# A two-layer image block on eight cores: TensorE waits for each half of an activation where it reads it, second weights awaited between two hidden tiles, copies placed anew, a mean row by one transposition

## The chip, the cores and the metric

The kernel runs on the 8 cores of one Trainium2 chip, one image per core, and the cores exchange nothing. A time is that of the slowest core in device microseconds. "The profile" is one execution taken by the hardware profiler and shown for its slowest core, core 5. A **mixture** below is one of the two expert stages, **0** the first and **1** the second.

## The reference, cut to what is computed

```python
x = x + L0_conv(ln_c(x), ...)               # deformable attention, 8 heads, 16 sampled positions
t = to_tokens(x)                            # 256 tokens of 128 channels in each image
t = t + L0_ffn(ln_t(t), ...)                # mixture 0
x = x + L1_conv(ln_c(from_tokens(t)), ...)  # channel stage, below
t = to_tokens(x)
t = t + L1_ffn(ln_t(t), ...)                # mixture 1

def ffn(x):                                 # 8 experts, the best two of each token count
    for e in range(8):
        h = gelu(x @ w1[e] + b1[e])         # 128 -> 512
        out = out + comb[:, e:e + 1] * (h @ w2[e] + b2[e])   # 512 -> 128

def L1_conv(x):                             # channel stage
    d, e = max(x, pixels), mean(x, pixels)
    y = softmax(d[:, None] * d[None, :] + e[:, None] * e[None, :])
    return broadcast(alpha * (d @ y) + beta * (e @ y))
```

All eight experts are computed for all tokens; `comb` is zero for the six that a token does not use.

## The kernel before

The five engines run programs written out by hand and meet in semaphores. Each product of the mixtures is made of three, so that rounded operands give enough precision: an operand is split into a high part (rounded) and a low part (the rest), and `three` (L444) adds high x high, weights' low x high, and weights' high x low.

**Units.** The 512 hidden rows of 8 experts are 32 tiles of 128. A mixture works through 17 units: 15 of two tiles and two of one. The unit's number is u, and an expert has two units of two tiles (the last has units 14, 15 and 16). For each unit TensorE does `hidden(u)` (L459), 6 products of 128x256 into a bank `pH`; ScalarE applies gelu in place (L651); the high part `hh` is a copy by ScalarE (L660) or VectorE (L895), as the strings `UNIT_HI` say, letter a or d, one per unit, one string per mixture; VectorE subtracts to get the low part `hl` (L897); and TensorE does `output(u)` (L487), 6 products into `pY`. TensorE's order is output(k), hidden(k + 4), and so on. Before the first product of output(k) it waits for `lo_done`, the low part of unit k, and where an expert begins also for the second weights' low part (`piece_ready`, L491) and for the bank `pY` (`prod_done`).

**Weights.** Each expert's weights come as two pieces: piece 2e holds its first weights, 2e + 1 its second. ScalarE copies the high part `wh` of the first ten pieces (L579, `HI_PIECES` says how many at each point), GpSimd's DMAs write the others; the low part `wl` is a subtraction by VectorE (L713) or GpSimd (L961).

**Token weights.** TensorE spreads `comb` over 128 rows by transpositions (L525), two experts at a time, and ScalarE copies them to `cb` (L645) after the unit that `CB_AT` names. In mixture 1 this holds for two experts only; the other six rows go through DRAM: TensorE turns `comb` (L532), ScalarE copies it to `comb_t` (L679), SyncE writes it out and reads it back spread over the partitions. VectorE then forms `prod` (L911) of each expert, which GpSimd adds to `acc` (L986).

**Channel stage.** Between the mixtures TensorE forms the mean of each channel as a column (L425), transposes the image (L427), forms the mean of each channel as a row with every partition holding it (L429), and, when VectorE has the maximum of each channel (L807), turns that column into such a row (L432). ScalarE copies the mean column to `de` (L624) and multiplies the row by it (`mean_part`, L627). VectorE adds the maximum's part (`scores_c`, L811), on which the softmax and the rest hang. `keep_clock` (L338) issues products of zeros.

Of the kernel before, what the change touches and what calls it, by code (L numbers as in the profile page):

```python
# [22 lines left out]
P = 128  # L23
CORES, SIDE = 8, 16
PIX = SIDE * SIDE
TT = PIX // P
# [22 lines left out]
for _name, _n in (("wq", P), ("ident", P), ("group", HEADS), ("w_off1", 1), ("b_off1", 1),  # L49
# [21 lines left out]

HI_PIECES = dict(dist=2, samples=2, x1t=3, xh=1, cb=2)
LO_PIECES = dict(samples=1, kv=1, sim=1, norm1=1, resid=1)
# [5 lines left out]
LEAD = 4  # L79
TAIL_AT = 11  # L80

SPREAD_AT = ([1, 1, 4, 6], [1])
CB_AT = ([3, 3, 7, 9], [3])
TURNED_AT = 1
# [3 lines left out]
UNIT_HI = ("aaadaaaaaddadaaaa",  # L88
           "aaaadadaddadadaaa")
UNIT_HI_ON = [{"a": "act", "d": "dve"}[letter] for letter in "".join(UNIT_HI)]  # L90
# [14 lines left out]
def metaformer(nc, x, xt, params, weights_in, out):  # L105
    ctx = ExitStack()
    with ctx:
# [224 lines left out]
        def _(pe):  # L332
# [79 lines left out]
            def channels():  # L412
# [13 lines left out]
                for t in range(TT):  # L426
                    transpose(tile(pB, t), xn[:, t], ident).then_inc(xnc_mm, 1)  # L427
                for t in range(TT):
                    last = mm(pH[2][:, 0:P], per_pixel[:].to_broadcast([P, P]), xn[:, t], start=t == 0, stop=t == TT - 1)  # L429
                last.then_inc(mean_row_mm, 1)  # L430
                pe.wait_ge(max_done, 1)
# [17 lines left out]
            def experts(n):  # L449
# [6 lines left out]
                def piece_ready(i):  # L456
                    pe.wait_ge(*split_off(i))

                def hidden(u):  # L459
                    e = UNIT[u][0] // J  # L460
# [13 lines left out]
                    if u == 0:  # L474

                        for i, (part, hi, lo) in enumerate(parts):
                            mm(part, hi, xh[:], start=i == 0, stop=False, skip_group_check=True)
                            mm(part, lo, xh[:], start=False, stop=False, skip_group_check=True)
                        pe.wait_ge(x_lo, n + 1)
                        for part, hi, lo in parts:  # L480
                            last = mm(part, hi, xl[:], start=False, stop=True, skip_group_check=True)
                    else:
                        for part, hi, lo in parts:
                            last = three(part, hi, lo, xh[:], xl[:], True, True)
                    last.then_inc(h_mm, 1)

                def output(u):  # L487
                    K = n * UNITS + u
                    e = UNIT[u][0] // J
                    if UNIT[u][0] % J == 0:  # L490
                        piece_ready(2 * (n * E + e) + 1)  # L491

                        if n * E + e >= 2:
                            pe.wait_ge(prod_done, n * E + e - 1)
                    pe.wait_ge(lo_done, K + 1)
                    for i, t in enumerate(UNIT[u]):
                        j = t % J
                        part = slice(i * PIX, (i + 1) * PIX)
                        last = three(pY[e % 2][:, 0:PIX], wh[n][:, e, J + j, :], wl[n][:, e, J + j, :],
                                     ring(hh, K)[:, part], ring(hl, K)[:, part], j == 0, j == J - 1)  # L500
                    last.then_inc(y_mm, 1)

                def logits():
# [34 lines left out]
                for k in range(1, LEAD):  # L538
                    hidden(k)
                for k in range(UNITS):  # L540
                    output(k)
                    if k + LEAD < UNITS - 2:
                        hidden(k + LEAD)
                    if k == TAIL_AT:
# [15 lines left out]
        def _(act):  # L560
# [72 lines left out]
            def experts(n):  # L633
# [28 lines left out]
                for k in range(UNITS):  # L662
# [7 lines left out]
                    if k == 0:  # L670
# [3 lines left out]
                        fn(ex[:, :, 0:wide], shift[:, :, 0:wide], ACT.Tanh, scale=0.5).then_inc(ex_done, 1)  # L674
                    if n == 0 and k == CB_AT[n][0]:
                        weights_hi(HI_PIECES["cb"])
                    if n == 1 and k == CB_AT[n][0]:
# [393 lines left out]
```

## Time and profile before

| | us |
|---|---|
| median of 3 runs | 87.75 (87.65 to 87.78) |
| profiled execution, whole | 88.38 |
| its span on core 5, first to last instruction | 86.6 |
| spans of the 8 cores | 85.2 to 86.6 |
| TensorE busy on core 5 | 79.1 (91%) |
| VectorE, ScalarE, GpSimd busy | 60.0, 59.7, 53.2 |

On core 5 mixture 0 runs from about 21.5 to 47.8 us, the channel stage from there to 58.5, mixture 1 to 83.3. In a timeline each row gives the start and the duration in us, the engine, the line, the operation, output <- inputs, and the form; in brackets is the engine's idle time before it and what ended that. TensorE's products overlap, so the pace is the distance from one start to the next and not the duration. Rows that stand one after the other on an engine are sometimes merged (x2), and then the duration is that of all. The granted TensorE clock is a share of full speed, in tenths in the row of slices and in hundredths after the engines' busy times in the row of a stretch; the two numbers at the end of that are the share of DMA engines busy and GB/s.

### The profile page before, as it was taken

What the parts mean: (1) busy time and instruction counts of PE and PEld (TensorE: products, weight loads), DVE (VectorE), ACT (ScalarE), POOL (GpSimd) and SP (SyncE); (2) the same over time, 40 slices, a digit from 0 to 9 for tenths busy, and PEclk for the clock granted to TensorE, in tenths of its full rate; (3) what the DMA queues carried; (4) which work ended last, traced back from release to release, by engine and by line L of the source; (5) the groups of instructions that cost most, each with busy time, mean ns of one, the idle gap of its engine ahead of it and who ended that gap; (6) DMA issues with size and microseconds to landing.
All of it is one profiled execution on the core that took longest, in us unless ns stands there. A gap on an engine that the chain in (4) does not pass through costs nothing.

```text
span 86.6 us, 1686 instructions; the slowest of 8 cores (85.2 to 86.6 us)
## 1 busy us (share of the span) xinstructions
PE 79.1 (91%) x547; PEld 65.1 (75%) x547; DVE 60.0 (69%) x172; ACT 59.7 (69%) x140; POOL 53.2 (61%) x61
## 2 busy tenths in 40 slices
PE   5998988989999999999999989789999999999940
PEld 2344547353999989999999746429999899999930
DVE  1342588876987538579987545538795996999880
ACT  4215797894799999999699023834999994876800
POOL 1030050739959897999975089595029999996300
PEclk9999999999999999999888899999999999999997
DMA  1399999879999999999999910430000174000001
GB/s 33 100 297 313 271 316 299 322 197 301 269 286 288 318 344 305 310 367 326 375 316 308 320 57 0 104 138 8 0 0 4 31 160 184 0 0 0 0 0 61
DMA packets 4920, 15.86 MB, mean 183 GB/s; under 512 B 552, under 2 KB 1200, under 8 KB 4912
## 3 DMA queue, kind: packets, MB, share of 16 engines
q1 hardware_dynamic: 3040, 9.58, 36.0%
q0 software_dynamic: 1584, 5.77, 22.7%
q10 hardware_dynamic: 288, 0.41, 1.6%
q8 instruction: 4, 0.07, 0.3%
q14 instruction: 4, 0.03, 0.1%
HBM read 15.62 MB, written 0.14 MB: 182 GB/s over the span
## 4 chain that ended last, share of the span: by engine, by line
PE 39%; POOL 27%; issue 18%; DVE 9%; ACT 3%; POOLq 0%; DVEq 0%; ACTq 0%
POOL wl L961 14%; PE pH L338 8%; POOL wh L966 7%; PE pY L445 4%; PE pY L447 4%; PE pY L446 4%; POOL acc L986 4%; PE pH L445 3%; PE pH L446 3%; PE pH L447 3%; POOL rstd L971 2%; DVE xn L729 1%; PE pA L361 1%; ACT pH L651 1%; DVE hh L895 1%
## 5 line engine op out<-in xcount | busy, mean ns | idle before, releaser
L961 POOL TENSOR_TENSOR wl<-raw,wh 128x512 fp32r<-128x512 f32 x27 | 34.2, 1288 | 9.9 <-DVE comb L885 4.8
L651 ACT ACTIVATE pH<-pH,par 128x256 f32<-128x256 f32 x60 | 24.1, 450 | 4.6 <-PE pH L447 2.9
L897 DVE TENSOR_TENSOR hl<-pH,hh 128x512 fp32r<-128x512 f32 x30 | 20.5, 690 | 6.2 <-ACT hh L660 4.4
L338 PE MATMUL pH<-idle 128*128 128x512 bf16 x62 | 18.6, 437 | 0.9 <-DVE idle L940 0.9
L445 PE MATMUL pY<-hh,wh 128*128 128x256 f32 x64 | 19.0, 296 | 0.3 <-DVE hl L897 0.3
L447 PE MATMUL pY<-hl,wh 128*128 128x256 f32 x64 | 18.2, 285 | 0.0
L446 PE MATMUL pY<-hh,wl 128*128 128x256 f32 x64 | 18.1, 283 | 0.0
L445 PE MATMUL pH<-xh,wh 128*128 128x256 f32 x56 | 16.0, 286 | 0.0
L446 PE MATMUL pH<-xh,wl 128*128 128x256 f32 x56 | 15.9, 283 | 0.0
L447 PE MATMUL pH<-xl,wh 128*128 128x256 f32 x56 | 15.8, 282 | 0.0
L660 ACT ACTIVATE hh<-pH 128x512 fp32r<-128x512 f32 x20 | 12.0, 599 | 1.7
L445 PEld LDWEIGHTS pY<-hh,wh 128*128 128x128 f32 x64 | 12.4, 194 | 0.8 <-issue 0.7
L338 PEld LDWEIGHTS pH<-idle 128*128 128x128 bf16 x62 | 6.9, 114 | 7.5 <-issue 3.5
L446 PEld LDWEIGHTS pY<-hh,wl 128*128 128x128 f32 x64 | 12.4, 195 | 0.0
L447 PEld LDWEIGHTS pY<-hl,wh 128*128 128x128 f32 x64 | 12.4, 193 | 0.0
L447 PEld LDWEIGHTS pH<-xl,wh 128*128 128x128 f32 x56 | 10.7, 191 | 0.0
L446 PEld LDWEIGHTS pH<-xh,wl 128*128 128x128 f32 x56 | 10.7, 191 | 0.0
L445 PEld LDWEIGHTS pH<-xh,wh 128*128 128x128 f32 x56 | 10.6, 190 | 0.0
L986 POOL TENSOR_TENSOR acc<-acc,prod 128x256 f32<-128x256 f32 x10 | 7.4, 741 | 2.7 <-DVE prod L911 2.5
L911 DVE SCALAR_TENSOR_TENSOR prod<-pY,par,cb 128x256 f32<-128x256 f32 x15 | 7.2, 478 | 1.7 <-issue 0.8
L971 POOL TENSOR_TENSOR rstd<-mv,half 128x2 f32<-128x2 f32 x4 | 2.9, 716 | 8.8 <-DVE mv L722 8.8
L573 ACT ACTIVATE xn<-xn,rstd 128x128 f32<-128x128 f32 x4 | 1.6, 401 | 8.3 <-POOL rstd L971 8.3
(212 smaller groups left out, 118.8 us busy)
## 6 DMA issues: line engine op xcount, KB each, us to landing
raw<-in_weights SPq DMA_DIRECT2D x16, 512.0 KB, 8.4
wh<-in_weights POOLq DMA_DIRECT2D x11, 512.0 KB, 14.5
cb<-comb_rows SPq DMA_DIRECT2D x2, 384.0 KB, 5.4
par<-in_params ACTq DMA_DIRECT2D x1, 249.5 KB, 4.8
par<-in_params ACTq DMA_DIRECT2D x1, 152.0 KB, 2.8
xt_in<-in_xt SPq DMA_DIRECT2D x1, 128.0 KB, 2.6
x_c<-in_x SPq DMA_DIRECT2D x1, 128.0 KB, 4.7
out<-x_moe SPq DMA_DIRECT2D x1, 128.0 KB, 1.8
```

The lines of the kernel that those rows point to most:

```text
L338: mm(pH[1][:], idle[:].to_broadcast([P, P]), idle[:].to_broadcast([P, 4 * P]), start=True, stop=True)
L445: mm(bank, hi, mh, start=first, stop=False)
L446: mm(bank, lo, mh, start=False, stop=False)
L447: return mm(bank, hi, ml, start=False, stop=last)
L651: last = fn(one, one, ACT.Gelu, bias=col(f"b1_{n}")[:, t:t + 1])
L660: fn(ring(hh, K), unit_bank(u), ACT.Copy).then_inc(hi_act, 1)
L897: tt(ring(hl, K), unit, ring(hh, K).bitcast(F32), ALU.subtract).then_inc(lo_done, 1)
L911: stt(prod[:, e % 2], pY[e % 2][:, 0:PIX], col(f"b2_{n}")[:, e:e + 1], cb[:, e], ALU.add, ALU.mult)\
L961: tt(w_rows(wl, i), raw_rows(i), w_rows(wh, i).bitcast(F32), ALU.subtract).then_inc(w_lo["pool"], 1)
L966: nc.gpsimd.dma_start(flat(wh[e // E][:, e % E]), weights_in[e // E, e % E])\
L971: tt(rstd[:], mv[:, :, 1], half[:], ALU.pow).then_inc(root_done, 1)
L986: tt(acc[:], (resid[n] if e == 0 else acc)[:], prod[:, e % 2], ALU.add).then_inc(acc_done, 1)
```

## The change

It has four parts. TensorE's `output(u)` waits for the high part before its first product and for the low part only before its third. The wait for the second weights moves from `output` to a point between the two tiles of the `hidden` that is issued just ahead of it (the last experts keep it in `output`). In mixture 0 one of two weight copies by ScalarE moves from after unit 3 to after unit 2, and one of two `cb` copies from after unit 3 to after unit 5; in mixture 1 the high part of unit 3 goes from ScalarE to VectorE. In the channel stage the mean row is made by one transposition of the mean column, after ScalarE has copied that, in place of the products at L429.

```diff
-HI_PIECES = dict(dist=2, samples=2, x1t=3, xh=1, cb=2)
+HI_PIECES = dict(dist=2, samples=2, x1t=3, xh=1, gelu=(0, 0, 1, 1))
...
-CB_AT = ([3, 3, 7, 9], [3])
+CB_AT = ([3, 5, 7, 9], [3])
...
-           "aaaadadaddadadaaa")
+           "aaaddadaddadadaaa")
...
-                for t in range(TT):
-                    last = mm(pH[2][:, 0:P], per_pixel[:].to_broadcast([P, P]), xn[:, t], start=t == 0, stop=t == TT - 1)
-                last.then_inc(mean_row_mm, 1)
+
+                pe.wait_ge(mean_done, 1)
+                transpose(pH[2][:, 0:P], de[:, 1:2].to_broadcast([P, P]), ident).then_inc(mean_row_mm, 1)
...
-                def hidden(u):
+                def hidden(u, piece=None):
...
-                        for part, hi, lo in parts:
+                        for i, (part, hi, lo) in enumerate(parts):
+                            if i == 1 and piece is not None:
+                                piece_ready(piece)
...
-                        piece_ready(2 * (n * E + e) + 1)
+                        if u >= UNITS - 2 - LEAD:
+                            piece_ready(2 * (n * E + e) + 1)
...
-                    pe.wait_ge(lo_done, K + 1)
+                    pe.wait_ge(*unit_hi(K))
...
-                        last = three(pY[e % 2][:, 0:PIX], wh[n][:, e, J + j, :], wl[n][:, e, J + j, :],
-                                     ring(hh, K)[:, part], ring(hl, K)[:, part], j == 0, j == J - 1)
+                        y, hi, lo = pY[e % 2][:, 0:PIX], wh[n][:, e, J + j, :], wl[n][:, e, J + j, :]
+                        mm(y, hi, ring(hh, K)[:, part], start=j == 0, stop=False)
+                        mm(y, lo, ring(hh, K)[:, part], start=False, stop=False)
+                        if i == 0:
+                            pe.wait_ge(lo_done, K + 1)
+                        last = mm(y, hi, ring(hl, K)[:, part], start=False, stop=j == J - 1)
...
-                    if n == 0 and k == CB_AT[n][0]:
-                        weights_hi(HI_PIECES["cb"])
+                    if n == 0 and k < len(HI_PIECES["gelu"]):
+                        weights_hi(HI_PIECES["gelu"][k])
```

The order of instructions shows it at three places. On **TensorE**, mixture 0, the second tile of hidden(7) and then output(4); the names in brackets are the semaphores waited for (`w_lo_dve` stands for the second weights' low part). Before:

```order
L445 MATMUL pH3<-xh,wh0 128x256
L446 MATMUL pH3<-xh,wl0 128x256
L447 MATMUL pH3<-xl,wh0 128x256
L445 MATMUL pY0<-hh,wh0 128x256 [waits lo_done,prod_done,w_lo_dve]
L446 MATMUL pY0<-hh,wl0 128x256
L447 MATMUL pY0<-hl,wh0 128x256
```

The same place in the changed kernel:

```order
L445 MATMUL pH3<-xh,wh0 128x256 [waits w_lo_dve]
L446 MATMUL pH3<-xh,wl0 128x256
L447 MATMUL pH3<-xl,wh0 128x256
L504 MATMUL pY0<-hh,wh0 128x256 [waits hi_act,prod_done]
L505 MATMUL pY0<-hh,wl0 128x256
L508 MATMUL pY0<-hl,wh0 128x256 [waits lo_done]
```

The three waits of one product are now at three products: the weights three products earlier, the low part two later.

On **ScalarE**, mixture 0, from the high part of unit 2 to the gelu of unit 6 (`pH0` to `pH3` are the banks of units 4, 5, 2 or 6, and 3). Before:

```order
L660 ACTIVATE hh<-pH2 128x512 [waits gelu_done]
L651 ACTIVATE pH3<-pH3,par 128x256 [waits h_mm]
L651 ACTIVATE pH3<-pH3,par 128x256
L579 ACTIVATE wh0<-raw 128x512 [waits w_in4] x2
L645 ACTIVATE cb<-pA 128x512 [waits cb_mm]
L645 ACTIVATE cb<-pB 128x512 [waits cb_mm]
L651 ACTIVATE pH0<-pH0,par 128x256 [waits h_mm]
```

In the changed kernel:

```order
L673 ACTIVATE hh<-pH2 128x512 [waits gelu_done]
L592 ACTIVATE wh0<-raw 128x512 [waits w_in4]
L664 ACTIVATE pH3<-pH3,par 128x256 [waits h_mm]
L664 ACTIVATE pH3<-pH3,par 128x256
L592 ACTIVATE wh0<-raw 128x512 [waits w_in4]
L658 ACTIVATE cb<-pA 128x512 [waits cb_mm]
L664 ACTIVATE pH0<-pH0,par 128x256 [waits h_mm]
...
L673 ACTIVATE hh<-pH1 128x512 [waits gelu_done,y_mm]
L658 ACTIVATE cb<-pB 128x512 [waits cb_mm]
L664 ACTIVATE pH2<-pH2,par 128x256 [waits h_mm]
```

One weight copy now stands ahead of the gelu of unit 3, and the second `cb` copy between units 5 and 6, no longer ahead of unit 4.

On **TensorE**, channel stage, between the transposed image and the maximum's row. Before:

```order
L425 MATMUL pH0<-per_pixel,xn 128x1 [waits xn1_done]
L427 MATMUL pB<-par,xn 128x128 x2
L429 MATMUL pH2<-xn,per_pixel 128x128 x2
L432 MATMUL pA<-par,de 128x128 [waits max_done]
L435 MATMUL pH3<-par,x_moe0 128x128 [waits moe_done]
```

In the changed kernel:

```order
L425 MATMUL pH0<-per_pixel,xn 128x1 [waits xn1_done]
L427 MATMUL pB<-par,xn 128x128 x2
L430 MATMUL pH2<-par,de 128x128 [waits mean_done]
L432 MATMUL pA<-par,de 128x128 [waits max_done]
L435 MATMUL pH3<-par,x_moe0 128x128 [waits moe_done]
```

Two products without a wait have become one transposition that waits for ScalarE's copy.

## Rows read from the trace of the kernel before

**Rows 1.** Timeline of TensorE, end of hidden(7) and start of output(4), mixture 0.
```profile
31.53 0.28 PE L447 MATMUL pH<-xl,wh 128*128 128x256 f32 x1
31.98 0.36 PE L445 MATMUL pY<-hh,wh 128*128 128x256 f32 x1 [0.17 <-DVE hl L897]
```

**Rows 2.** Timeline of TensorE, first two products of output(0) and of output(3), mixture 0.
```profile
24.93 0.36 PE L445 MATMUL pY<-hh,wh 128*128 128x256 f32 x1
25.13 0.28 PE L446 MATMUL pY<-hh,wl 128*128 128x256 f32 x1
...
30.22 0.28 PE L445 MATMUL pY<-hh,wh 128*128 128x256 f32 x1
30.34 0.28 PE L446 MATMUL pY<-hh,wl 128*128 128x256 f32 x1
```

**Rows 3.** Timeline of VectorE, low parts of units 1 and 4, mixture 0.
```profile
25.66 0.68 DVE L897 TENSOR_TENSOR hl<-pH,hh 128x512 fp32r<-128x512 f32 x1
...
31.14 0.69 DVE L897 TENSOR_TENSOR hl<-pH,hh 128x512 fp32r<-128x512 f32 x1 [1.39 <-PE pY L447]
```

**Rows 4.** Timeline of ScalarE, from the weight copies to the gelu of unit 4, mixture 0.
```profile
27.36 1.16 ACT L579 ACTIVATE wh<-raw 128x512 fp32r<-128x512 f32 x2
28.56 0.60 ACT L645 ACTIVATE cb<-pA 128x512 f32<-128x512 f32 x1
...
29.53 0.81 ACT L651 ACTIVATE pH<-pH,par 128x256 f32<-128x256 f32 x2
```

**Rows 5.** Timelines of VectorE, low parts of units 10 and 11, and TensorE, output(10), mixture 0.
```profile
40.34 1.29 DVE L897 TENSOR_TENSOR hl<-pH,hh 128x512 fp32r<-128x512 f32 x2
...
41.48 0.28 PE L445 MATMUL pY<-hh,wh 128*128 128x256 f32 x1
```

**Rows 6.** Channel stage on core 5: timelines of TensorE, ScalarE and VectorE.
```profile
52.00 0.61 PE L429 MATMUL pH<-xn,per_pixel 128*128 128x128 f32 x4
52.68 0.32 PE L432 MATMUL pA<-par,de 128*128 128x128 f32 x1
...
51.92 0.17 ACT L624 ACTIVATE de<-pH 128x1 f32<-128x1 f32 x1 [0.65 <-PE pH L425]
52.70 0.37 ACT L627 ACTIVATE mean_part<-pH,de 128x128 f32<-128x128 f32 x1 [0.61 <-PE pH L429]
...
53.20 0.35 DVE L811 SCALAR_TENSOR_TENSOR scores_c<-pA,de,mean_part 128x128 f32<-128x128 f32 x1 [0.58 <-ACT mean_part L627]
```

**Rows 7.** Timeline of TensorE, start of output(0) and of output(4), mixture 1.
```profile
61.87 0.28 PE L447 MATMUL pH<-xl,wh 128*128 128x256 f32 x1
62.06 0.36 PE L445 MATMUL pY<-hh,wh 128*128 128x256 f32 x1
...
68.36 0.28 PE L447 MATMUL pH<-xl,wh 128*128 128x256 f32 x1
68.80 0.35 PE L445 MATMUL pY<-hh,wh 128*128 128x256 f32 x1 [0.17 <-DVE hl L897]
```

**Rows 8.** Mixture 1: transpositions, ScalarE's copy of them, and unit 4 on VectorE.
```profile
65.20 0.60 PE L525 MATMUL pB<-par,comb 128*128 128x128 f32 x4
...
65.84 0.60 ACT L645 ACTIVATE cb<-pB 128x512 f32<-128x512 f32 x1
...
67.24 0.69 DVE L895 CAST hh<-pH 128x512 fp32r<-128x512 f32 x1 [0.22 <-ACT pH L651]
67.97 1.39 DVE L897 TENSOR_TENSOR hl<-pH,hh 128x512 fp32r<-128x512 f32 x2
```

**Rows 9.** Timelines of VectorE, third `prod` of mixture 1, and of GpSimd, weights of mixture 1.
```profile
72.50 0.48 DVE L911 SCALAR_TENSOR_TENSOR prod<-pY,par,cb 128x256 f32<-128x256 f32 x1 [0.83 <-issue]
...
68.88 2.56 POOL L961 TENSOR_TENSOR wl<-raw,wh 128x512 fp32r<-128x512 f32 x2
```

**Rows 10.** Clock in 40 slices of the span; one stretch with busy us by engine.
```profile
PEclk9999999999999999999888899999999999999997
...
45.00:50.00 5.00, 5.00 (x35) 4.39 (x35) 3.60 (x11) 2.53 (x6) 1.60 (x2) 0.81 0.95 312
```

More of the change, by code:

```diff
@@ L498, in output, with second_piece @@
                         part = slice(i * PIX, (i + 1) * PIX)
-                        last = three(pY[e % 2][:, 0:PIX], wh[n][:, e, J + j, :], wl[n][:, e, J + j, :],
-                                     ring(hh, K)[:, part], ring(hl, K)[:, part], j == 0, j == J - 1)
+                        y, hi, lo = pY[e % 2][:, 0:PIX], wh[n][:, e, J + j, :], wl[n][:, e, J + j, :]
[4 more added lines that the diff above has]
+                        last = mm(y, hi, ring(hl, K)[:, part], start=False, stop=j == J - 1)
                     last.then_inc(y_mm, 1)
+                def second_piece(u):
+                    e = UNIT[u][0] // J
+                    return 2 * (n * E + e) + 1 if UNIT[u][0] % J == 0 and u < UNITS - 2 - LEAD else None
                 def logits():
@@ L538, in experts @@
                 for k in range(1, LEAD):
-                    hidden(k)
+                    hidden(k, second_piece(0) if k == LEAD - 1 else None)
                 for k in range(UNITS):
@@ L542, in experts @@
                     if k + LEAD < UNITS - 2:
-                        hidden(k + LEAD)
+                        hidden(k + LEAD, second_piece(k + 1))
                     if k == TAIL_AT:
```

## The prediction

> **What bounds the kernel now.** I read the list of cores first: core 5 is the slowest with a span of 86.6 us; the profiled execution took 88.38, so 1.8 us lie around the span, and the median of the runs, 87.75, is 0.63 below it. Then I read TensorE's timeline through both mixtures for the distance between starts. A product of 128x256 follows the one before at 0.12 us (30.22 to 30.34 [rows 2]), and TensorE keeps this for nearly all of the 384 products of the mixtures; so both are bound by TensorE, and what can be saved is only where the distance is larger. The places are the same on all eight cores. Each mixture has one real stall, at output(4): 0.45 and 0.44 in place of 0.12 [rows 1, 7], ended by VectorE's low part. And some outputs have their second product 0.20 after the first in place of 0.12 (24.93 to 25.13 [rows 2]). That is what a wait costs that is met just too late for the weights to be loaded under the product before: 0.08 us. Output(0) and output(1) of mixture 0 have it (unit 1's low part ends at 25.66 + 0.68 = 26.34 [rows 3], its output starts at 26.43). Output(3), whose low part was long there, has none, so a wait that is already met costs nothing. (Where transpositions stand ahead of an output the 0.20 appears too, with the low part long done; the change leaves these.) Between the mixtures everything hangs on a chain through ScalarE, VectorE and GpSimd, and the question there is which engine is last ahead of `scores_c`.
>
> **Waits of TensorE, mixture 0.** From the end of a low part to the product released by it I take 0.15: 31.14 + 0.69 = 31.83 to 31.98 [rows 1, 3]. The third product of an output starts two distances, 0.24, after the first. Output(0) was released at 24.93, its third product would start at 25.17, so the 0.08 goes. Output(1) would now start at 26.35, its third product at 26.59, and the low part is released at 26.49: this 0.08 goes as well, though it is near enough to come back; bounds 0 to 0.08. TensorE then arrives at output(4) 0.16 earlier.
>
> **Copies on ScalarE, mixture 0.** Ahead of the gelu of unit 4 at 29.53 stand two weight copies, 0.58 each, and two `cb` copies, 0.49 from start to start [rows 4]. One weight copy now comes ahead of the gelu of unit 3, which changes nothing for unit 4. The gelu of unit 3, which ended at about 27.4, ends at 28.0; its high and low part on VectorE, 0.7 each, are done at about 29.5 and due at output(3), 30.06. (The first `prod` moves back a little with them, and GpSimd's first addition, behind which GpSimd has idle time.) The second `cb` copy is gone from there: the gelu of unit 4 starts 0.49 earlier, its low part ends at 31.34 and is released at 31.49. Output(4) would start at 31.53 + 0.12 - 0.16 = 31.49 and needs the low part at 31.73 only. The whole stall goes, 0.45 - 0.12 = 0.33 and the 0.08 behind it: **0.40**. Without the moved copy the later wait alone would leave 31.98 against 31.73, and 0.08: bounds 0.08 and 0.40, and I take the upper one, as the copy's 0.49 has a row.
>
> The copy now stands between units 5 and 6, so from unit 6 on ScalarE, which is busy without a gap there, is where it was, and VectorE behind it too, while TensorE comes 0.56 earlier (0.08 + 0.08 + 0.40). The slack of every later output shrinks by that. The shortest is output(10): its low part ends at 40.34 + 0.69 = 41.03 and is released at 41.18; the output would start at 41.48 - 0.56 = 40.92 and its third product at 41.16 [rows 5]. That is 0.02 and the 0.08 of the missed load: **-0.10**, bounds 0 and -0.2. After it ScalarE waits for TensorE again, so the stage's end follows. Mixture 0 gives 0.56 - 0.10 = **0.46**. Four slices of the span, 8.7 us, have a lower granted clock at its end, 0.81 [rows 10]; I take this stretch as it is.
>
> **Mean row.** Before, ScalarE waits for L429, 52.00 to 52.61, and `mean_part` runs 52.70 to 53.07; VectorE starts at 53.20 [rows 6]. Now the transposition waits for the copy at L624, which ends at 52.09; with up to 0.15 for the handover and the 0.32 of the like transposition at L432 it ends at 52.41 to 52.56, so `mean_part` ends at 52.87 to 53.02. The row of the maximum, bound by VectorE's reduction and not moved, ends at 52.68 + 0.32 = 53.00 and becomes the last. `scores_c` then starts at about 53.05: **0.15** gained, on the path of all cores. Bounds 0.05 (the slow handover, 53.02 + 0.13) and 0.16. A loss is excluded, as even the slow one ends earlier than L429 did. Behind the new wait on TensorE stands the maximum's transposition, which is due only at 52.68.
>
> **Mixture 1**, in its own time. Output(0) starts 0.19 after the product before at 61.87, in place of 0.12, and its second product is 0.08 late again [rows 7]. The low part is released at 62.06, and the third product would be due at 62.23. **0.15** gained, and the turned weights come 0.15 earlier. The high part of unit 3 leaves ScalarE; but the `cb` copy at 65.84 is bound by the transpositions that end at 65.20 + 0.60 = 65.80 [rows 8], so what ScalarE is freed of becomes idle time, and the gelu of unit 4 gains only the 0.15. Its high part on VectorE starts at 67.09, its low part at 67.82, ends at 68.51 and is released at 68.65. Output(4) would start at 68.36 + 0.12 - 0.15 = 68.33, where the high part is done, and its third product at 68.57: 0.08 too early, and the missed load costs another 0.08. Of the 0.40 at this place 0.16 stays: **0.24**, bounds 0 and 0.40. The lower one is for VectorE, which has the copy of unit 3 now, 0.69 like that of unit 4; it stood idle for 0.22 ahead of unit 4 [rows 8], so I take no delay. Further on VectorE waits for the rows that come through DRAM, until 72.50 [rows 9]. They leave with `comb_t`, 0.15 earlier. Behind them come a `prod`, a high and a low part, to 74.3; output(8) stands 48 products behind output(4), at 68.80 + 5.76 = 74.56, so it has 0.26. It loses 0.39 and gains 0.15 and the 0.24 of the later wait: it holds, and so does what follows at the same pace. Mixture 1 gives 0.15 + 0.24 = **0.39**.
>
> **Second weights.** Their wait moves three products earlier. GpSimd's pieces are done ahead; that of output(8) in mixture 1 is made in the first half of 68.88 to 71.44 [rows 9] and now due at about 74, over 3 us later. Cost 0. If a piece were late, the second tile of that hidden and the output would stand behind it, and at worst it costs what it cost at the output.
>
> **Sum**: 0.46 + 0.15 + 0.39 = 1.00 us. 88.38 becomes 87.4 in a profile, the median 87.75 becomes 86.75.
>
> **Rivals.** (a) All stalls go: no loss at output(10), and none at output(4) of mixture 1: 0.56 + 0.15 + 0.55 = 1.26, so 86.5. It needs releases 0.1 sooner than the 0.15 that I took; that at output(1) of mixture 0 took 0.09 (26.34 to 26.43), which speaks for it. 13 in 100. (b) The wait comes back elsewhere: VectorE and ScalarE have little idle time in the mixtures, and where the rows of mixture 1 come later than on core 5, TensorE meets them at output(8). Then mixture 1 gives 0, output(10) costs 0.2, and the sum is 0.36 + 0.15 = 0.5: 87.25. 19 in 100. (c) The change does not do what it says: a wait ahead of the third product's weights holds the queue as one ahead of the first. Then outputs 0 and 1 gain nothing, output(4) of mixture 0 still gains 0.40 through ScalarE, output(10) costs 0.18, mixture 1 gives 0, the mean row 0.15: 0.37, 87.4. Against it: at output(3) a wait that is met leaves the pace at 0.12 [rows 2]. 6 in 100. (d) No change: with fewer gaps the clock drops in mixture 1 as it does in mixture 0. At 0.81 a product of 0.118 takes 0.145 at most, and 35 products in 5 us [rows 10] among other work 0.133 to 0.143; 8.7 us of it hold some 63, each 0.015 to 0.025 dearer, 0.9 to 1.6 us, and the lower end just takes back the gain: 87.7. Against it: the other slices are at full clock, mixture 1 among them. 6 in 100. (e) **Slower**: the channel stage has less work for TensorE (the passes of L429, 0.61 us, become one of 0.32 with a wait ahead), and if TensorE's clock fell to the lower of its levels, 1.2 for 2.4 GHz, each product at the start of mixture 1 would cost another 0.12. From 9 products on the gain of 1.00 is gone; 20 would give 87.75 - 1.00 + 2.4 = 89.15. Against it: L432 is a transposition with a wait ahead too, and no such fall follows it [rows 6, 7]. 4 in 100. The Trainium skill ("TensorE: Matmul & The Clock Gate", Part 4: PE-mode transpose) says that for the clock a transposition does not count as busy time in the way of a product, which speaks for (e); the trace does not settle it, since zero products of L338 lie around both. The forecast holds 52 in 100.
>
> **Range and chances.** 86.4 to 87.4 takes in (a), (b) and the edge of (c). Faster is the forecast, (a), (b) and (c): 0.90; within 0.2%, about what a measurement can tell, is (d): 0.06; slower is (e): 0.04.
>
> **What would show it.** Right: no gap at output(4) of mixture 0; a distance of about 0.2 once at output(10) of mixture 0 and after the third product of output(4) in mixture 1; `scores_c` 0.15 nearer to the copy at L624; spans of all cores shorter by 0.9 to 1.1. Wrong: a new gap between the two tiles of a hidden, at output(8) or near the end of mixture 1; `mean_part` later than the maximum's row by more than 0.1; a granted clock below 1 in mixture 1.

## The result, and the profile after

The changed kernel takes 86.62 us (median of 4 runs, 86.45 to 86.67) against 87.77 for the kernel before beside it (87.65 to 88.14): a ratio of 0.987 (95% interval 0.9855 to 0.9886), 1.15 us less. The forecast was 86.75, its range 86.4 to 87.4. The profiled execution fell by more, from 88.38 to 86.62.

The list of cores, of the kernel before and then of the changed one (span and mean granted clock), says why:

```profile
core 5: 86.6 us, clock 0.974
...
die 0 (median of its cores): 85.7 us, clock 0.998
die 1 (median of its cores): 86.3 us, clock 0.981
```

```profile
core 5: 84.8 us, clock 1.000
...
die 0 (median of its cores): 84.4 us, clock 0.999
die 1 (median of its cores): 84.6 us, clock 0.998
```

Before, cores 4 to 7 had a stretch of 8.7 to 8.9 us at a granted clock of 0.81, and cores 0 to 3 had none. After, no core has it. The granted clock in 40 slices of the span, from the page of the changed kernel (against [rows 10]):

```profile
PEclk9999999999999999999999999999999999999999
```

So spans of core 5 mix two things. What the edits do is read from the distances between starts of the same instructions, before on cores 0 to 3 and after on all eight. They agree from core to core within 0.03 us, but for the two single cores noted. The end in the last row is that of VectorE's last sum `x_moe`; the transfer out behind it takes 2.1 to 2.4 us in both kernels:

| from start to start, us | before | after | gained |
|---|---|---|---|
| mixture 0: output(0) to output(5) | 8.90 | 8.35 | 0.55 |
| output(5) to output(10) | 7.65 | 7.65 | 0 |
| output(10) to output(11) | 1.43 | 1.43 | 0 |
| output(11) to the products of L425 | 7.73 | 7.73 | 0 |
| L425 to `scores_c` | 1.93 | 1.82 | 0.11 |
| `scores_c` to the first product of mixture 1 | 5.36 | 5.36 | 0 |
| that product to output(0) | 3.49 | 3.41 | 0.08 |
| mixture 1: output(0) to output(4) | 6.74 | 6.34 | 0.40 |
| output(4) to output(5) | 1.50 | 1.53 | -0.03 |
| output(5) to output(8) | 4.28 (core 2: 4.68) | 4.28 | 0 |
| output(8) to output(9) | 1.43 (core 2: 1.50) | 1.43 (core 6: 1.83) | 0 |
| output(9) to the end of `x_moe` | 8.33 | 8.33 (cores 0 and 7: 8.27) | 0 |

The sum is 1.11, beside the 1.15 of the medians. On core 5 the stretch at 0.81 had cost another 0.64 (output(10) to (11) 1.57, and 8.23 in the row below it). Without it core 5 would have had a span of 86.0, and the slowest would have been core 2 with 86.2, which was late at output(8). That would be about 88.0 in place of 88.38. Whether the executions behind the median of 87.77 had the stretch is not shown, as only the profiled one has its clock on record.

**Mixture 0.** Timeline of TensorE on core 5 of the changed kernel, at output(0), output(4) and output(10).

```profile
24.97 0.28 PE L504 MATMUL pY<-hh,wh 128*128 128x256 f32 x1
25.10 0.28 PE L505 MATMUL pY<-hh,wl 128*128 128x256 f32 x1
...
31.43 0.28 PE L447 MATMUL pH<-xl,wh 128*128 128x256 f32 x1
31.55 0.28 PE L504 MATMUL pY<-hh,wh 128*128 128x256 f32 x1
...
31.79 0.28 PE L508 MATMUL pY<-hl,wh 128*128 128x256 f32 x1
...
40.97 0.28 PE L504 MATMUL pY<-hh,wh 128*128 128x256 f32 x1
...
41.21 0.28 PE L508 MATMUL pY<-hl,wh 128*128 128x256 f32 x1
```

Output(0) has 0.13 in place of its 0.20 [rows 2], output(4) 0.12 in place of its 0.45 [rows 1]; output(10) comes 0.51 earlier than in [rows 5] and has no gap. VectorE and ScalarE of the same core, low parts of units 4 and 10, and the copies:

```profile
30.56 0.69 DVE L910 TENSOR_TENSOR hl<-pH,hh 128x512 fp32r<-128x512 f32 x1 [0.72 <-ACT hh L673]
...
40.24 1.29 DVE L910 TENSOR_TENSOR hl<-pH,hh 128x512 fp32r<-128x512 f32 x2
...
27.91 0.64 ACT L592 ACTIVATE wh<-raw 128x512 fp32r<-128x512 f32 x1
28.46 0.60 ACT L658 ACTIVATE cb<-pA 128x512 f32<-128x512 f32 x1
28.96 0.81 ACT L664 ACTIVATE pH<-pH,par 128x256 f32<-128x256 f32 x2
...
31.74 0.59 ACT L658 ACTIVATE cb<-pB 128x512 f32<-128x512 f32 x1
```

The second `cb` copy stands at 31.74, so the gelu of unit 4 starts at 28.96 in place of 29.53 [rows 4], and its low part ends at 31.25 for a product at 31.79. That is 0.57 sooner, where the moved copy accounts for 0.49: the copy of `pA` ahead of it also comes 0.10 sooner, at 28.46 in place of 28.56 [rows 4]. Unit 10 has the same 0.10: its low part ends at 40.93, before at 41.03 [rows 5]. (The two executions begin mixture 0 within 0.02 of each other on this core.)

**Mean row.** Channel stage on core 5, TensorE, ScalarE and VectorE:

```profile
50.99 0.32 PE L430 MATMUL pH<-par,de 128*128 128x128 f32 x1
51.53 0.32 PE L432 MATMUL pA<-par,de 128*128 128x128 f32 x1 [0.21 <-DVE de L820]
...
50.77 0.17 ACT L637 ACTIVATE de<-pH 128x1 f32<-128x1 f32 x1 [0.65 <-PE pH L425]
51.41 0.37 ACT L640 ACTIVATE mean_part<-pH,de 128x128 f32<-128x128 f32 x1 [0.47 <-PE pH L430]
...
51.94 0.35 DVE L824 SCALAR_TENSOR_TENSOR scores_c<-pA,de,mean_part 128x128 f32<-128x128 f32 x1 [0.47 <-PE pA L432]
```

`mean_part` ends at 51.78, the maximum's row at 51.85, and the releaser of `scores_c` is now L432, not `mean_part` [rows 6].

**Mixture 1.** Output(4) on core 5, TensorE and VectorE:

```profile
67.06 0.28 PE L504 MATMUL pY<-hh,wh 128*128 128x256 f32 x1
67.18 0.28 PE L505 MATMUL pY<-hh,wl 128*128 128x256 f32 x1
67.30 0.39 PE L508 MATMUL pY<-hl,wh 128*128 128x256 f32 x1
67.52 0.28 PE L504 MATMUL pY<-hh,wh 128*128 128x256 f32 x1
...
65.83 0.69 DVE L908 CAST hh<-pH 128x512 fp32r<-128x512 f32 x1 [0.22 <-ACT pH L664]
66.55 1.39 DVE L910 TENSOR_TENSOR hl<-pH,hh 128x512 fp32r<-128x512 f32 x2
```

The low part ends at 66.55 + 0.69 = 67.24, and the third product starts on its beat at 67.30, 0.06 later. What stays of the stall is the 0.22 behind it, where a product should follow at 0.12. This is a missed load: the wait was met too late for the third product's weights to be loaded ahead of it, and the product behind it comes 0.10 late.

### The profile page after: what moved, and what is told of

It reads as the page before. It is cut to its first block, busy times and chain, and to the rows that moved or that the text cites. A ratio compares the mean times of both kernels' runs of the same rounds, so it can differ in the third digit from the quotient of the medians.

```text
span 84.8 us, 1677 instructions; the slowest of 8 cores (84.1 to 84.8 us)
## 1 busy us (share of the span) xinstructions
PE 77.3 (91%) x544; PEld 63.4 (75%) x544; DVE 60.3 (71%) x173; ACT 59.0 (70%) x139; POOL 53.4 (63%) x61
## 4 chain that ended last, share of the span: by engine, by line
PE 43%; POOL 26%; issue 18%; DVE 8%; ACT 1%; POOLq 0%; DVEq 0%; ACTq 0%
POOL wl L974 14%; PE pH L338 8%; POOL wh L979 7%; PE pY L508 5%; PE pY L504 4%; PE pY L505 4%; PE pH L445 4%; PE pH L446 4%; PE pH L447 4%; POOL rstd L984 3%; POOL acc L999 2%; DVE xn L742 1%; PE pA L361 1%; PE pH L387 1%; PE pH L372 1%
## 5 line engine op out<-in xcount | busy, mean ns | idle before, releaser
L504 PE MATMUL pY<-hh,wh 128*128 128x256 f32 x64 | 18.3, 287 | 0.0
L673 ACT ACTIVATE hh<-pH 128x512 fp32r<-128x512 f32 x19 | 11.4, 600 | 1.6
L908 DVE CAST hh<-pH 128x512 fp32r<-128x512 f32 x11 | 7.5, 683 | 0.8 <-ACT pH L664 0.7
```

The source lines that it names most:

```text
L504: mm(y, hi, ring(hh, K)[:, part], start=j == 0, stop=False)
L673: fn(ring(hh, K), unit_bank(u), ACT.Copy).then_inc(hi_act, 1)
```

## The experiments

All kernels compute the whole result, and "changed" is the kernel after. They ran on two other chips, the pause, the kernel before and the last two experiments on one of them, the rest on the other. On both the kernel before takes 88.6 to 88.7, and all versions have stretches at 0.81 (before was profiled only beside the pause). So the distances, in parts outside such a stretch, say what an edit does, and the medians what remains of it. Theory: each edit gives what its own stage shows.

**The low part's wait ahead of the first product again**, all else as changed:

```diff
-                    pe.wait_ge(*unit_hi(K))
+                    pe.wait_ge(lo_done, K + 1)
...
-                        if i == 0:
-                            pe.wait_ge(lo_done, K + 1)
```

> The changed kernel, but TensorE waits for the low part ahead of the first product of an output again, as before; all else as changed. My accounting: outputs 0 and 1 of mixture 0 get their late second product back (0.16 us), output(4) there stays without a gap (low part 0.30 ahead), output(10) stays whole; from output(0) to output(5) 8.35 becomes 8.51. Mixture 1: output(0) 0.15 later and output(4) 0.40 in place of the 0.10 now, some 0.45 in all. Sum +0.6 us: about 87.2 against 86.6 changed and 87.8 before. Rival, that the placement of copies does the work and the later wait only the missed loads: +0.2 to +0.3 us, about 86.9.

Measured: 88.66 against 88.64 for before, ratio 0.9986 (0.9957 to 1.0014). Output(0) to (5) in mixture 0 is 8.48 (+0.13 on changed), product to output(0) in mixture 1 3.49, output(0) to (4) 6.74, (4) to (5) 1.50: mixture 1 is that of before. Output(5) to (10) became 7.76, 0.11 more than in either kernel, which I had not expected. Core 0, TensorE and VectorE at output(10):

```profile
41.17 0.28 PE L447 MATMUL pH<-xl,wh 128*128 128x256 f32 x1
41.40 0.38 PE L504 MATMUL pY<-hh,wh 128*128 128x256 f32 x1
...
40.56 1.29 DVE L908 TENSOR_TENSOR hl<-pH,hh 128x512 fp32r<-128x512 f32 x2
```

The low part ends at 41.25 and the product comes at 41.40, a gap of 0.23. ScalarE of the same core shows what made it late:

```profile
28.10 0.64 ACT L590 ACTIVATE wh<-raw 128x512 fp32r<-128x512 f32 x1
28.77 0.60 ACT L656 ACTIVATE cb<-pA 128x512 f32<-128x512 f32 x1
```

The `cb` copy starts 0.67 after the weight copy, where in the changed kernel it is 0.55 (27.91 to 28.46). It starts 0.03 after the transpositions into `pA` end (28.14 + 0.60), and these come later by the 0.13 that TensorE lost at outputs 0 and 1. So the wait's place carries 0.13 + 0.11 + 0.45 = 0.69 of the 1.11, and the stall at output(4) of mixture 0 is gone without it, by the copies' new places alone. The median lies 0.58 above that of changed on the same chip (88.08, below), as expected.

**The second `cb` copy back** ahead of unit 4's gelu:

```diff
-CB_AT = ([3, 5, 7, 9], [3])
+CB_AT = ([3, 3, 7, 9], [3])
```

> The changed kernel, but the second cb copy of mixture 0 stands after unit 3 again, ahead of the gelu of unit 4. My accounting: the low part of unit 4 ends 0.49 later, 0.19 after the output would start and 0.05 before the third product; with the handover that is 0.01 to 0.10 late and 0.1 for the missed load: +0.1 to +0.2 us in mixture 0, nothing elsewhere, 86.75. Rival, that the moved copy carries the whole 0.40 of output(4) (the later wait does nothing there): +0.4 us, 87.0.

Measured: 87.95, ratio 0.9885 (0.984 to 0.9929). Output(0) to (5) 8.46, 0.11 more than changed. Core 2, VectorE's low part of unit 4 and TensorE's output(4):

```profile
31.09 0.69 DVE L910 TENSOR_TENSOR hl<-pH,hh 128x512 fp32r<-128x512 f32 x1 [1.20 <-PE pY L508]
...
31.84 0.38 PE L508 MATMUL pY<-hl,wh 128*128 128x256 f32 x1
32.06 0.28 PE L504 MATMUL pY<-hh,wh 128*128 128x256 f32 x1
```

The later wait leaves one missed load, 0.22 from 31.84 to 32.06, where it stands alone. So the two edits overlap: the copy is worth 0.11 beside the later wait, and some 0.4 without it (8.90 before, 8.48 in the first experiment). The median, lower than that of changed on the same chip (88.08), does not follow the stage. Here the stretch at 0.81 begins on six cores at 41.4 to 41.9 us and on two at 33.3 and 33.5; what that means comes below.

**Both weight copies together** again, ahead of unit 4's gelu:

```diff
-gelu=(0, 0, 1, 1)
+gelu=(0, 0, 0, 2)
```

> The changed kernel, but both weight copies of ScalarE stand after unit 3 of mixture 0, back to back. In the changed trace the two apart take 0.52 and 0.55 us from start to start, together before they took 1.20. If being apart saves that 0.1 us, ScalarE and VectorE are 0.1 later from unit 4 on and output(10), whose low part is 0.20 ahead of its third product less the handover, stays whole or loses one missed load: 0 to +0.1 us. Rival, that the place of the copy is worth more (unit 4 late): +0.3 us.

Measured: 88.1, ratio 0.9922 (0.9891 to 0.9953); 8.35 and, outside the stretch, 7.65: nothing moves. ScalarE on core 0:

```profile
26.90 1.16 ACT L592 ACTIVATE wh<-raw 128x512 fp32r<-128x512 f32 x2
27.98 0.60 ACT L658 ACTIVATE cb<-pA 128x512 f32<-128x512 f32 x1
```

From the start of the two copies to the next instruction it is 1.08. Before it was 28.56 - 27.36 = 1.20 [rows 4], so there ScalarE stood idle for 0.12 ahead of the `cb` copy. It started 0.04 after the transpositions into `pA` ended, core 5 of the kernel before:

```profile
27.92 0.60 PE L525 MATMUL pA<-par,comb 128*128 128x128 f32 x4
```

It had been waiting for TensorE. A kernel that brings TensorE there earlier brings ScalarE earlier too, and that is the 0.1 that output(10) had over in the changed kernel; the first experiment, in which TensorE comes later by 0.13, took it back.

**Products for the mean row again**:

```diff
-                pe.wait_ge(mean_done, 1)
-                transpose(pH[2][:, 0:P], de[:, 1:2].to_broadcast([P, P]), ident).then_inc(mean_row_mm, 1)
+                for t in range(TT):
+                    last = mm(pH[2][:, 0:P], per_pixel[:].to_broadcast([P, P]), xn[:, t], start=t == 0, stop=t == TT - 1)
+                last.then_inc(mean_row_mm, 1)
```

> The changed kernel, but the mean row is made by the two products on the transposed image as before. From L425 to scores_c 1.82 becomes 1.93 again: +0.11 us, 86.7, all mixtures as changed. Rival, that the transposition changes TensorE's clock or the start of mixture 1: from scores_c to the first product of mixture 1 (5.36) or the pace after it differs.

Measured: 88.32, ratio 0.9945 (0.9916 to 0.9974). L425 to `scores_c` 1.93 (+0.11); from there to mixture 1 5.36 and to output(0) 3.40 to 3.42, as changed. Core 5:

```profile
52.93 0.32 PE L433 MATMUL pA<-par,de 128*128 128x128 f32 x1
52.95 0.37 ACT L641 ACTIVATE mean_part<-pH,de 128x128 f32<-128x128 f32 x1 [0.61 <-PE pH L430]
53.45 0.35 DVE L825 SCALAR_TENSOR_TENSOR scores_c<-pA,de,mean_part 128x128 f32<-128x128 f32 x1 [0.58 <-ACT mean_part L641]
```

`mean_part` is last again. The transposition gives 0.11 and leaves TensorE's clock alone.

**The changed kernel once more**, on the chip of the runs above:

> The changed kernel itself, beside the versions of this call. Stages as in its first profile: 8.35 us from output(0) to output(5) of mixture 0, 1.82 from L425 to scores_c, 3.41 and 6.34 and 1.53 to outputs 0, 4 and 5 of mixture 1. If the gain of 1.15 us does not depend on the chip, the ratio to before is again 0.987; where the granted clock is lower in a stretch of both kernels, the stalls removed there count a little more.

Measured: 88.08 against 88.60, ratio 0.993 (0.9904 to 0.9956), half of the first gain, though 8.35, 1.82, 3.41, 6.34 and 1.53 are all there (8.39 and 8.41 for the first on two cores, where the stretch reaches into it). What differs is output(5) to (10), 8.37 to 8.64 on all eight cores in place of 7.65: the clock is at 0.81 from 32.9 to 33.8 us on. The profiled execution took 88.63, the longest of the eleven. Starts of stretches here and below are where the granted clock changes, and the pace of the products with it, from 0.118 to 0.134. In the kernel with the wait ahead of the first product the stretch began on six cores at 41.0 to 41.7, on two at 33.5 and 33.8; with the mean row's products on six at 33.0 to 33.4 and on two at 41.2 to 41.5. Two theories: where it begins is chance, or it hangs on the gaps that TensorE has before, the one of 0.45 at output(4) above all.

**A pause at output(4)**: in mixture 0 it waits, ahead of its first product, for the high part of the next unit as well.

```diff
-                    pe.wait_ge(*unit_hi(K))
+                    pe.wait_ge(*unit_hi(K + 1 if K == 4 else K))
```

> The changed kernel, but output(4) of mixture 0 also waits for the high part of unit 5, which comes some 0.4 us later: a stall like that of the kernel before, in the same place, and all else as changed. It tests what the clock hangs on, on the chip where the changed kernel's stretch of granted clock 0.81 begins at 30 to 34 us. Theory C (the stretch begins sooner because TensorE has no gap at output(4)): from output(0) to output(5) 8.75 in place of 8.35, the stretch begins at 39 to 42 us on most cores, from output(5) to output(10) 7.65 in place of 8.6, and the time is 0.2 to 0.5 us below the changed kernel's, 87.7 against 88.1. Rival, that the place of the stretch is the chip's own or chance: it begins at 30 to 34 us all the same, and the time is 0.4 us above, 88.5.

Measured: 88.07 against 88.70, ratio 0.9937 (0.991 to 0.9964). Output(0) to (5) 8.86 (+0.51), output(5) to (10) 7.65, and the stretch begins at 41.3 to 44.6 us on all eight cores. The changed kernel itself was not run on this chip. What stands for it is the last experiment, whose mixture 0 is the same but for one wait that is long met. Stretches of core 1, TensorE (from:to, length, busy us with instructions, granted clock, DMA share, GB/s), first of that kernel and then with the pause:

```profile
32.00:34.00 2.00, 2.00 (x18) 0.87 0.98 313
34.00:36.00 2.00, 2.00 (x17) 0.81 1.09 354
```

```profile
30.00:32.00 2.00, 1.72 (x15) 1.00 1.11 371
...
34.00:36.00 2.00, 2.00 (x20) 1.00 1.05 369
...
40.00:42.00 2.00, 2.00 (x19) 0.95 1.12 340
42.00:44.00 2.00, 2.00 (x17) 0.81 1.03 324
```

With a pause of half a microsecond no core fell before 41.3, and core 1 fell 9 us later than without. The time had been expected at 87.7 and did not follow: the ratio to before is that of changed on the other chip (0.993), so the pause seems to cost what it saves. On its own chip this is not settled, as the two kernels nearest to changed have one execution (88.34) and three (88.38 to 89.31).

The gap need not be that large. Counted over the profiled executions, one of each version, the stretch began at 41 us or later on all eight cores of before and of the pause on this chip. It did so on six of eight in the first two experiments, which have no stall at output(4) but lose 0.11 to 0.13 by missed loads between output(0) and output(5). In the eight versions that lose nothing there (changed itself and the other seven) it did so on none or two of eight, ten of 64 in all. So where it begins hangs on what TensorE loses before, and chance has a share.

The Trainium skill ("TensorE: Matmul & The Clock Gate", Part 1: The HAM clock gate) knows this third level: with three or more cores of a die at dense products a limiter of the current takes the die to 13/16 of 2.4 GHz. The level agrees (0.81). But here the cores go by pairs, with stretches of the same length in both, and a pair of a die can begin 8 us after the other one. The changed kernel on the first chip ran all eight cores without a gap through mixture 0 at 1.00, and in mixture 1, with the same products, no profiled execution falls.

**The kernel before, profiled** beside it on that chip:

> The kernel before itself, for its profile on this chip. If the chip takes back part of the gain by its clock, its stretches of 0.81 begin near 40 us on all cores (mean granted clock of its runs here 0.982 and 0.966 by die against 0.974 and 0.965 of the changed kernel), output(5) to output(10) is 7.65 and L425 to scores_c 1.93 or, inside a stretch, 2.1.

Measured: one execution of 91.18. On its slowest core the clock was at 0.50 from 15.7 to 19.1 us and mixture 0 began 3 us late, so its time tells nothing. The stretch began at 41.1 to 44.2 us on all eight cores; output(5) to (10) is 7.65 to 7.67 on seven cores and 7.98 on the late one, where the stretch reaches into it.

**The four high-part products of both tiles first**, then the wait, then the two of the low part:

```diff
-                        if i == 0:
-                            pe.wait_ge(lo_done, K + 1)
-                        last = mm(y, hi, ring(hl, K)[:, part], start=False, stop=j == J - 1)
...
+                    for j, part in tiles:
+                        mm(y, wh[n][:, e, J + j, :], ring(hh, K)[:, part], start=j == 0, stop=False)
+                        mm(y, wl[n][:, e, J + j, :], ring(hh, K)[:, part], start=False, stop=False)
+                    pe.wait_ge(lo_done, K + 1)
+                    for j, part in tiles:
+                        last = mm(y, wh[n][:, e, J + j, :], ring(hl, K)[:, part], start=False, stop=j == J - 1)
```

> The changed kernel, but an output of two tiles does the four products that need only the high part first, then the wait for the low part, then the two that need it, so the low part is due 0.48 after the output's start in place of 0.24. Theory: the 0.10 left at output(4) of mixture 1 goes (from there to output(5) 1.43 in place of 1.53), and a core whose rows from DRAM come late (0.3 at output(8) on one core of the changed trace) loses 0.06 in place of 0.3. -0.1 us on most cores, up to -0.4 on a late one. Rival, that the order of accumulation or of weight loads costs something: the pace of 0.118 within the output changes.

Measured: 88.03, ratio 0.9914 (0.9877 to 0.9951). Output(4) to (5) 1.42 (-0.11) on all cores; the missed load is gone. Core 4 has 1.65 at output(8), so a late core still loses 0.23 there, where 0.06 was expected.

**The turned weights earlier** in mixture 1, and the first spread ones with them, between the two tiles of hidden(5):

```diff
+                def spread_early():
+
+                    turned_weights()
+                    token_weights(0)
...
-                        hidden(k + LEAD, second_piece(k + 1))
+                        hidden(k + LEAD, second_piece(k + 1), spread_early if n == 1 and k == TURNED_AT else None)
...
-                    if n == 1 and k == TURNED_AT:
-                        turned_weights()
...
-                        if at == k:
+                        if at == k and n == 0:
```

> The changed kernel, but in mixture 1 the turned and the first spread token weights stand between the two tiles of hidden(5) in place of behind it, 0.36 us earlier, when comb is just there. Theory: ScalarE's copies and the gelu of unit 4 were bound by these transpositions; all come 0.2 to 0.35 earlier, the missed load at output(4) goes (-0.10 us), and the rows from DRAM leave 0.3 earlier, which takes the late core's 0.3 at output(8) away. Against that stand one or two more changes from transpositions to products of 0.08 each. Sum -0.1 to +0.05 us. Rival, that the gelu of unit 4 hangs on ScalarE itself: no change at output(4).

Measured: 88.27 (5 runs, too spread for an interval). Output(0) to (4) 6.36 to 6.40 (+0.02 to 0.06), (4) to (5) 1.41 to 1.43 (-0.10 to 0.12), and no core is late at output(8).

**Both of these**:

> Both of the two before: high products first, and the transpositions between the tiles of hidden(5). Theory: the 0.10 at output(4) can go only once; what the two share is also the late core at output(8), which loses nothing now. -0.1 us against the changed kernel on most cores, and the slowest core gains 0.3 where rows come late. If transpositions cost 0.08 more each, it is no better than high products first alone.

Measured: 88.24, ratio 0.9898 (0.9845 to 0.995); 6.37 to 6.40, 1.41 to 1.43, no late core. The stages are 0.05 to 0.1 better than those of changed, but by the intervals neither this nor the first of the three can be told from it (0.993), and the second has no interval.

**Unit 3's high part and the waits for second weights back** as before:

```diff
-           "aaaddadaddadadaaa")
+           "aaaadadaddadadaaa")
...
-                        if u >= UNITS - 2 - LEAD:
-                            piece_ready(2 * (n * E + e) + 1)
+                        piece_ready(2 * (n * E + e) + 1)
...
-                    return 2 * (n * E + e) + 1 if UNIT[u][0] % J == 0 and u < UNITS - 2 - LEAD else None
+                    return None
```

> The changed kernel, but the high part of unit 3 in mixture 1 is ScalarE's again and the wait for the second weights stands in the output again, in both mixtures. My accounting: the weights' wait costs nothing anywhere, and ScalarE's copy of unit 3 fills time in which it waits for transpositions, so all stages stay: 8.35, 7.65 (at full clock), 3.41, 6.34, 1.53, with at most 0.05 at output(4) of mixture 1. Rival, that unit 3 on VectorE is what removed the stall of mixture 1: the sum of 6.34 and 1.53 grows by 0.2 to 0.4.

Measured: 88.83 (3 runs). Outside the stretch the distances are those of changed; output(0) to (4) 6.34, (4) to (5) 1.53. Both edits move nothing here.

**A second wait ahead of the third product**, for a semaphore that has long been there:

```diff
                         if i == 0:
+                            pe.wait_ge(gelu_done, K + 1)
                             pe.wait_ge(lo_done, K + 1)
```

> The changed kernel, but the third product of an output waits for two semaphores, the low part and one that is long met. In the traces a product that waits for the low part alone starts 0.06 us after its end (72.91 to 72.97), one that waits for two or three 0.12 to 0.15 (31.83 to 31.98). If the number of waits does this, output(4) of mixture 1 starts its third product 0.06 to 0.09 later and output(4) to output(5) is 1.59 to 1.62 in place of 1.53, with all other outputs whole. Rival, that the handover is long only where TensorE stands idle ahead of an output: 1.53 stays.

Measured: 88.34 (one execution); output(4) to (5) 1.59 on all eight cores (+0.06). Core 0, VectorE and TensorE:

```profile
68.00 1.39 DVE L911 TENSOR_TENSOR hl<-pH,hh 128x512 fp32r<-128x512 f32 x2
...
68.83 0.36 PE L509 MATMUL pY<-hl,wh 128*128 128x256 f32 x1
```

The low part ends at 68.69, the product comes 0.14 later, where with one wait it was 0.06.

## Why the prediction was right, and where its steps were not

- **What bounds the kernel, and where the gaps are**: right. All of the gain lies at the places named, and nowhere else.
- **Outputs 0 and 1 and output(4) of mixture 0**, 0.08 + 0.08 + 0.40: 0.55 measured. Output(4) needs both edits only in part: the second experiment leaves all but 0.11 of the stage's gain with the copy back.
- **Output(10), -0.10**: wrong; it lost nothing. The step that failed is "from unit 6 on ScalarE, which is busy without a gap there, is where it was". It had a gap, of 0.12, which I took for work since the copy's start stood right behind the end of the instruction before. Consecutive instructions of ScalarE overlap by some 0.08 in such rows (1.16 long, 1.08 to the next start), so a start at the end is a wait. Its releaser was TensorE's transposition, and TensorE came earlier.
- **Mean row, 0.15**: 0.11. The maximum's row became the last, as said. The mis-sized term is the row's handover to VectorE, 0.09 (51.85 to 51.94) where I had 0.05. The transposition's own wait took 0.05 (50.94 to 50.99) of the 0.15 that I allowed.
- **Mixture 1, 0.39**: 0.45. Output(0) gave its 0.15 or so, half in each of two rows of the table. Output(4) gave 0.32 - 0.03 = 0.29 in place of 0.24. The mis-sized term is the release of the third product, 0.15 taken and 0.06 measured. The last experiment shows the reason, a third product with only one wait ahead of it. The missed load behind it was right in kind: 0.22 from 67.30 to 67.52.
- **Second weights, 0**, and the high part of unit 3, no delay: right, as a run without both shows the same distances.
- **Output(8)**: it holds on core 5, as said, but rival (b) came true on core 6, where the low part is late. VectorE and TensorE:

```profile
72.22 0.69 DVE L910 TENSOR_TENSOR hl<-pH,hh 128x512 fp32r<-128x512 f32 x1
...
72.44 0.19 PEld L505 LDWEIGHTS pY<-hh,wl 128*128 128x128 f32 x1
72.55 0.28 PE L505 MATMUL pY<-hh,wl 128*128 128x256 f32 x1
...
72.97 0.19 PEld L508 LDWEIGHTS pY<-hl,wh 128*128 128x128 f32 x1 [0.34 <-DVE hl L910]
72.97 0.39 PE L508 MATMUL pY<-hl,wh 128*128 128x256 f32 x1
...
73.19 0.28 PE L504 MATMUL pY<-hh,wh 128*128 128x256 f32 x1
```

  0.42 in place of 0.12, and 0.22 behind it, 0.40 in all. Before, core 2 had such a stall of 0.47, and most later executions have one or two such cores, so the change neither made nor cured it. It did not set the end here: core 6 had the second longest span. The row of the weights also shows what a missed load is: they are loaded 0.11 ahead of their product as a rule, and here with it. The Trainium skill ("TensorE: Matmul & The Clock Gate", Part 1: The HAM clock gate; the queue of TensorE can pull a weight load ahead of products that still run) describes the rule, and the trace agrees with it, with 0.08 to 0.10 as the price where the load can't be pulled ahead.
- **The clock, "I take this stretch as it is"**: wrong on every chip. Where the forecast was made the stretch was absent after; on the other chips it came 8 us earlier and cost more. From output(5) to L425 the changed kernel takes 18.34 there on core 4 in place of 16.81, 1.53 more. A stretch that begins at 41.3 costs 0.67 in the same rows (7.65 + 1.60 + 8.23 on core 0 with the pause, on the other chip), and 0.23 in the two rows behind. By this estimate the early stretch is 0.6 dearer, out of 1.11, which leaves 0.5; 88.60 - 88.08 = 0.52 was measured. So rival (d) was right in kind, fewer gaps and a lower clock, and had the wrong mixture; it took half of the gain and not all. That the total of 86.75 came out is in part luck: the first chip did not do this. The sizes that missed (output(10) and output(4) of mixture 1, where 0.10 and 0.05 more came than forecast, and the mean row, 0.04 less) make 0.11 together.
- **Rival (a)** missed by little, 86.5 against 86.62, about as near as the forecast: output(10) was whole, output(4) of mixture 1 nearly. **(c)** is refuted by the first experiment: the wait's place alone carries 0.69. **(e)** is refuted by the fourth. The Trainium skill ("TensorE: Matmul & The Clock Gate", Part 4: PE-mode transpose) has a transposition not count toward the clock as a product does; here the way from `scores_c` to mixture 1 is 5.36 with it and with the products, so whatever it counts, nothing hangs on it here.

Open: what on the first chip kept the clock at 1.00, why a short gap puts the stretch off, and why mixture 1 does not fall in any profiled execution. One that was not profiled has a mean granted clock of 0.88 on one die, and where it fell, and to which level, is not known. The DMA traffic is one difference between the mixtures (331 GB/s from 40 to 45 us against 0 from 60 to 65, core 5 after), but no run changed it.

## What to carry to other kernels

Put a wait ahead of the operand that needs it, not ahead of the group, with no second wait beside it, and count a copy's move and a wait's move at the same stall together, since either may do alone what both are credited with. A ScalarE instruction that starts at the very end of the one before it may be waiting; look for its releaser before calling the engine busy. When a kernel is bound by TensorE on all cores, read the granted clock by stretches on more than one chip: closing its gaps can be paid back there.

## What was not expected of the hardware

- A product released by one semaphore started 0.06 after the end of the operand's last write; with a second wait beside it, long met, 0.14.
- On two of three chips a stretch at 0.81 of TensorE's clock, 5 to 18 us long, begins on most cores at 32.4 to 33.8 us where TensorE has lost nothing in mixture 0. With a gap of half a microsecond at 31 us it begins on all at 41.1 to 44.6, and with missed loads of 0.11 to 0.13 in sum on six of eight at 41.0 to 41.9.
- Two executions of one kernel, on two chips, differ by 1.5 us on a core by this stretch alone, while every distance outside it, but that of a core late at output(8), repeats within about 0.05.
